# Dealing the first block's work over the steps of an LSTM by one table, with weights split in thirds and own tokens picked from the tiles

## The chip, the cores and the metric

The kernel runs as one program on the 8 cores of a Trainium2 chip (dies of cores 0 to 3 and 4 to 7). Each core has TensorE (PE), VectorE (DVE), ScalarE (ACT), GpSimd (POOL) and SyncE (SP), which here issues nearly all DMAs. The metric is device time in microseconds of the slowest core; the cores do not speak to each other.

## The reference

There are 4 sequences of 512 tokens with 256 features, and one condition vector for each. Four blocks follow one another, a conditioned layer and then a mixture of experts in each:

```
block 0: h = LN(cond); low-rank factors A, B = gelu(h @ w1) @ w2      (rank 8)
         y = x @ (base + A @ B^T) ; x1 = x + 0.5 * top-2-of-8 relu experts(y)
block 1: r = LSTM-like recurrence over the 512 tokens (256 units) of x1,
         then 2 shared + 2 of 8 routed gelu experts (256 -> 1024 -> 256)
block 2: tanh cell on the result, then top-2-of-8 linear experts
block 3: low-rank conditioned down/up layers (again factors of the condition),
         shared gated unit for all tokens, plus one of 8 gated experts
         for the tokens that index_b, index_t name
```

## The kernel before

**Who does what.** Two cores share a sequence. Both run its whole recurrence, which can't be divided, and each computes the experts of half of the tokens, its *own* ones. Tokens are dealt in three windows (0 to 230, 230 to 386, 386 to 512); of each, one core owns the first half and the other the second (115, 78 and 63 tokens).

**Step and slot.** The recurrence has 512 steps. In `step(t)` TensorE multiplies the hidden state, in two fp16 parts, by the recurrent weights in two fp16 parts; VectorE adds the pairs of columns (line 857); ScalarE takes tanh (606, 608); VectorE makes the cell (862); ScalarE takes tanh again (611); VectorE writes the hidden state (870 for the fp16 part H, 871 for the fp32 row). It is one chain through three engines. After each step stands a *slot*: a little of all other work, written behind that step in each engine's program. All engines count the same slots, and every engine works strictly in its own order, so what stands in a slot for VectorE is done before its part of the next step. Slot k means what stands behind step k.

**What the slots 0 to 229 hold.** `PLAN` gives each part a list of entries, one entry a slot, and `first` runs them:
- slots 0 to 71: tiles 1 to 3 of 128 tokens (tile 0 runs ahead of step 0). Each goes through block 0 and has 24 slots: xT (transpose), y0T (matmuls by the low-rank matrix, 12 of them in two slots), log0 and h0 (gate and experts' first product), rank0, tanh0, soft0, sum0, gate0 (choice of experts), g0T and h0T (transposes), out0 (13 matmuls in four slots), x1T, and eight times xp, the input part of the gates for the recurrence (matmuls, ScalarE line 643, VectorE line 980). Tile 1 has eight xq more, beside other entries, for the rest of tile 0.
- slots 72 to 112: the same block 0 without xp for the core's own tokens in three passes of 115, 78 and 63, from `x_own` in RXO, to give the rows RW that block 1 adds.
- slots 113 to 119: the late resident weights split into a high and a low fp16 part (`unit_hi` on ScalarE line 599, `unit_lo` on VectorE line 844), 512 columns a slot.
- slots 120 to 125: odd jobs: gains, the test of which own tokens the index lists name, and the product WhhT with condT (1767).
- slots 126 to 228: 12 weight sets of 4 units of 1024 columns, split by halves of 512 columns, one a slot: ScalarE the high part (770), VectorE the low part one slot later (1325). In two of three of these slots TensorE also multiplies a half row of the factors of block 3 (1361), 32 rows of 512 columns, for two matrices. Each matrix takes three more slots (`factor_bias`, `matrix_sum`, `matrix_lo`).

**Queues.** SP issues in the order of `RING`. Raw units land in a ring of three buffers; `load` waits until the unit three before is through (`raw_free`). Behind it come the factor rows that are due, each waiting for one of two HALF buffers to be free, and then `store` of the unit three before to `split_weights` in memory:

```python
while rows and SETS_A_FACTOR * rows[0] - 1 <= 2 * i:
    load_row(rows.pop(0))
if i >= RS:
    store(i - RS)
```

When all stores have landed SP reloads split sets for the chunks. A chunk is all of blocks 1 to 3 for one window's own tokens; chunk 0 fills the slots 230 to 385, chunk 1 those to 511, and chunk 2 runs behind the last step.

Of the kernel before, what the change touches and what calls it, by code (L numbers as in the profile page):

```python
# [9 lines left out]
ALU = mybir.AluOpType  # L10
# [19 lines left out]
R = 8  # L30
# [47 lines left out]
SETS_A_FACTOR = NEW * UPS // ((NPAIR - 1) * FUNITS)  # L78

SPLIT = list(range(SPLIT_NB, NEW)) + list(range(SPLIT_NB))  # L80

MATRIX_AT = {2 * SETS_A_FACTOR * FUNITS * w3: w3 for w3 in range(1, NPAIR)}
# [26 lines left out]
PARTS = [("tile", i) for i in range(TILES)] + [("own", q) for q in range(NQ)] + [("chunk", q) for q in range(NQ)]  # L109
# [38 lines left out]
def first_plan(tile, n, number):  # L148
# [4 lines left out]
    if 3 * n < 2 * P:  # L153

        plan[9:11] = [plan[9] + plan[10]]
        plan[1:3] = [plan[1] + plan[2]]
    if tile and number == 0:

        plan[5:8] = [one("tanh0") + one("soft0"), one("sum0"), h0[4:]]
    if tile and number == 1:  # L160
# [3 lines left out]
    if tile:  # L164
        plan += [one("x1T")] + [one("xp", u) for u in range(GC)]
    return plan
# [6 lines left out]
def chunk_plan(q):  # L173
# [36 lines left out]
    for e, name, i, cost in ((7, "bias3", 1, fp32 * D), (7, "bias3", 0, fp32 * D), (5, "g3T", 0, 2 * fp32 * n)):  # L210
# [13 lines left out]
PLAN = {_part: chunk_plan(_part[1]) if _part[0] == "chunk" else first_plan(_part[0] == "tile", P if _part[0] == "tile" else OWN[_part[1]], _part[1])  # L224
        for _part in PARTS}
# [34 lines left out]
def adaln_lstm_moe(nc, a, out, split):  # L260
    with ExitStack() as ctx:
# [11 lines left out]
        def early(i, at, n, rows=P):  # L273
# [15 lines left out]
        RWL = early(2, HW + (TILES + NQ) * D, D)  # L289
        DWH, DWL = sb("DWH", [P, NPAIR * C * D], F16), sb("DWL", [P, NPAIR * C * D], F16)  # L290
        HD = sb("HD", [P, 2 * C * R * R])
# [59 lines left out]
        f_fill, f_bias, dw_fill, dw_sum, dw_hi, dw_lo = (  # L351
            sem(n) for n in ("f_fill", "f_bias", "dw_fill", "dw_sum", "dw_hi", "dw_lo"))
        s_eq, s_in, s_gain = (sem(n) for n in ("s_eq", "s_in", "s_gain"))
        d_fill, d_hi, d_free = sem("d_fill"), sem("d_hi"), sem("d_free")
# [58 lines left out]
        def firsts(part):  # L413
            return TILES * (part[0] != "tile") + (NQ if part[0] == "chunk" else part[1])
# [15 lines left out]
        def piece(n, u, half):  # L430
            r, _ = ring("set", n * UPS + u)
            o, at = half * (RU // 2), u % 2 * RU + half * (RU // 2)
            t, i = EW[u // 2][n % SPLIT_NB], SPLIT[n] * UPS + u
            return RAW[r][:, o:o + RU // 2], t[:, at:at + RU // 2], t[:, HW + at:HW + at + RU // 2], GAIN[:, i:i + 1]
# [11 lines left out]
        def _(sp):  # L446
# [34 lines left out]
            for what, i in RING:  # L481
# [29 lines left out]
            for i in range(SPLIT_NB):  # L511
                sp.wait_ge(split_out[i], 16 * UPS * (NEW // SPLIT_NB))

# [30 lines left out]
        def _(g):  # L544
# [13 lines left out]
            for i in range(1, TILES):  # L558
                g.dma_start(RXL[i], a["x"][i * P:(i + 1) * P, :]).then_inc(x_in, 16)
            for q in range(NQ):  # L560
                g.dma_start(RXO[q][0:OWN[q], :], a["x_own"][OWN_AT[q]:OWN_AT[q] + OWN[q], :]).then_inc(x_in, 16)
            for q in range(NQ):
# [3 lines left out]
                G.tensor_tensor(SM[0:n, 5:6], SM[0:n, 4:5], PW[0:n, 0:1], ALU.pow).then_inc(p_out, 1)  # L566
                g.wait_ge(xn_row, q + 1)
# [6 lines left out]
        def _(act):  # L574
# [16 lines left out]
            def unit_hi(what, i, slot, piece_=RU):  # L591
                o, w, sc = (EARLY_UNITS if what == "early" else LATE_UNITS)[i]
                r, use = ring(what, i)
                act.wait_ge(raw_in[r], 16 * (use + 1))
                for k in range(0, w, piece_):
                    if k:
                        slot()
                    e = min(w, k + piece_)
                    A_.activation(WH[:, o + k:o + e], RAW[r][:, k:e], ACT.Copy, scale=sc).then_inc(w_hi, 1)
# [28 lines left out]
            def run(part, slot, stages):  # L628
                for items in PLAN[part]:
# [5 lines left out]
            def first(part, n, slot):  # L635
# [18 lines left out]
                })  # L654
# [1272 lines left out]
```

## Time and profile before

| what | value |
|---|---|
| median of 3 runs | 1222.38 us (1218.0 to 1227.96) |
| the profiled execution, whole | 1233.19 us |
| its span on the slowest core (core 0) | 1231.4 us |
| the other cores' spans | 1201.7 to 1223.2 us |
| PE / DVE / ACT busy, share of span | 87% / 72% / 47% |
| first write of a hidden state (step 0) | 60.1 us |
| granted TensorE clock from step 0 to step 511 | 0.50 |

A line of the profile names engine, line of the kernel, operation, and output<-inputs; x is a count of instructions, and what follows "<-" in brackets is what ended an engine's idle time. EW is the buffer in which raw units, rows and split sets all lie, so EW<-in_stream is a load of a set, EW<-in_factors one of a factor row. PE is busy nearly always in the table's sense, yet much of that is the recurrence's own small matmuls, which wait for the chain; the share alone doesn't tell what bounds.

### The profile page before, as it was taken

Reading aid. Unit: us, or ns where it says so; the run is one execution under the profiler, and the core shown is the slowest. Engines: PE = TensorE matmul, PEld = TensorE weight load, DVE = VectorE, ACT = ScalarE, POOL = GpSimd, SP = SyncE. Lnnn points to the kernel's source line nnn. Section 1 sums busy time; section 2 is a strip of 40 time slices with the busy share of each in tenths; the row PEclk is TensorE's granted clock in tenths of the full one; section 3 lists DMA queues with packets and bytes.
Section 4 is the critical chain, followed back from the end, with each engine's and each line's share of the span. In section 5 each row is a group of like instructions: output and inputs, shape, how many; then the busy total and the mean of one; then the engine's idle time right before and its main releaser. Section 6 shows DMA issues by size and latency. Waiting matters only on the chain.

```text
span 1231.4 us, 56196 instructions; the slowest of 8 cores (1201.7 to 1231.4 us)
## 1 busy us (share of the span) xinstructions
PE 1069.4 (87%) x22268; PEld 907.1 (74%) x22268; DVE 884.5 (72%) x6982; ACT 577.5 (47%) x3189; POOL 11.1 (1%) x26
## 2 busy tenths in 40 slices
PE   6599888998867888888999999998999998998865
PEld 2377777776644555557999999897899897877854
DVE  1677777777767777777777777777877677787345
ACT  2345445444545555554555555333556553334631
POOL 1000000000000000000000000000000000000000
PEclk9655555555555555555555555555555555555788
DMA  9400000001499979977232323101134442110740
GB/s 270 136 3 3 3 3 3 3 3 43 116 255 245 255 230 261 267 230 248 82 111 101 140 107 138 43 31 71 38 108 172 144 162 84 71 71 2 249 167 3
DMA packets 39733, 143.88 MB, mean 117 GB/s; under 512 B 4440, under 2 KB 5096, under 8 KB 31021
## 3 DMA queue, kind: packets, MB, share of 16 engines
q1 hardware_dynamic: 39197, 139.63, 35.9%
q8 instruction: 175, 2.87, 1.0%
q14 instruction: 89, 0.73, 0.2%
q0 software_dynamic: 272, 0.66, 0.2%
HBM read 114.84 MB, written 25.43 MB: 114 GB/s over the span
## 4 chain that ended last, share of the span: by engine, by line
PE 53%; DVE 17%; issue 11%; DMA 10%; ACT 8%; SPq 1%; DVEq 1%; POOL 0%; POOLq 0%
PE DP L1456 12%; DMA EW<-in_factors 8%; PE AP L1456 6%; PE LGA L1385 6%; PE LGA L1390 5%; PE LGB L1390 5%; PE LGB L1385 5%; PE LGO L1390 3%; PE LGO L1385 3%; DVE H L870 3%; ACT TC L611 3%; PE AP L1361 2%; DVE XP L980 2%; ACT TG L606 2%; DVE EW L1325 2%
## 5 line engine op out<-in xcount | busy, mean ns | idle before, releaser
L606 ACT ACTIVATE TG<-LGA 128x3 f32<-128x3 f32 x512 | 88.3, 172 | 491.1 <-DVE LGA L857 490.6
L1385 PE MATMUL LGA<-H,WL 128*128 128x1 f16 x3072 | 198.8, 167 | 38.2 <-DVE H L870 32.0
L1385 PEld LDWEIGHTS LGA<-H,WL 128*128 128x128 f16 x3072 | 161.3, 105 | 54.9 <-DVE H L870 49.4
L870 DVE SCALAR_TENSOR_TENSOR H<-TOG,TC 128x1 f16<-128x1 f32 x1024 | 141.6, 162 | 83.6 <-ACT TC L611 43.2
L1385 PE MATMUL LGB<-H,WL 128*128 128x1 f16 x3072 | 194.1, 165 | 0.4 <-issue 0.4
L611 ACT ACTIVATE TC<-DC 128x1 f32<-128x1 f32 x1024 | 161.9, 199 | 15.6
L857 DVE TENSOR_REDUCE LGA<-LGA 128x3 f32<-128x6 f32 x512 | 94.0, 184 | 97.5 <-PE LGA L1390 89.0
L1390 PE MATMUL LGA<-H,WH 128*128 128x2 f16 x3072 | 159.1, 167 | 2.8 <-issue 2.7
L1385 PEld LDWEIGHTS LGB<-H,WL 128*128 128x128 f16 x3072 | 161.1, 104 | 0.5 <-issue 0.5
L1390 PE MATMUL LGB<-H,WH 128*128 128x2 f16 x3072 | 153.1, 165 | 2.7 <-issue 2.7
L1398 PEld LDWEIGHTS LGA<-XP,IDH 128*128 128x128 f16 x512 | 66.9, 131 | 115.6 <-ACT TG L606 83.3
L862 DVE SCALAR_TENSOR_TENSOR WORK<-TG 128x2 f32<-128x2 f32 x1024 | 135.1, 157 | 20.4 <-ACT TG L606 7.4
L1456 PE MATMUL AP<-QH,EW 128*128 128x115 f16 (+2 forms) x960 | 126.5, 258 | 7.0 <-issue 7.0
L1456 PE MATMUL DP<-GH,EW 128*128 128x115 f16 (+2 forms) x960 | 124.6, 256 | 6.0 <-issue 6.0
L1385 PE MATMUL LGO<-H,WL 128*128 128x1 f16 x2048 | 125.6, 165 | 1.5 <-issue 1.5
L1390 PE MATMUL LGO<-H,WH 128*128 128x2 f16 x2048 | 125.6, 165 | 0.5 <-issue 0.5
L1390 PEld LDWEIGHTS LGA<-H,WH 128*128 128x128 f16 x3072 | 121.7, 105 | 3.5 <-issue 2.9
L1398 PE MATMUL LGA<-XP,IDH 128*128 128x6 f16 x512 | 102.6, 200 | 24.8 <-ACT TG L606 20.3
L1390 PEld LDWEIGHTS LGB<-H,WH 128*128 128x128 f16 x3072 | 121.6, 104 | 3.0 <-issue 3.0
L1361 PE MATMUL AP<-EW,HD 128*8 128x256 f32 (+1 forms) x156 | 81.6, 639 | 30.4 <-DMA EW<-in_factors 28.8
L1456 PE MATMUL DP<-GL,EW 128*128 128x115 f16 (+2 forms) x480 | 103.1, 256 | 1.6 <-issue 1.6
L1456 PE MATMUL AP<-QL,EW 128*128 128x115 f16 (+2 forms) x480 | 104.4, 257 | 0.0
(283 smaller groups left out, 2654.8 us busy)
## 6 DMA issues: line engine op xcount, KB each, us to landing
EW<-split_weights SPq DMA_DIRECT2D x66, 1024.0 KB, 7.7
EW<-in_stream SPq DMA_DIRECT2D x48, 512.0 KB, 7.0
split_weights<-EW SPq DMA_DIRECT2D x48, 512.0 KB, 8.8
EW<-in_factors SPq DMA_DIRECT2D x32, 256.0 KB, 8.0
EW<-in_factors SPq DMA_DIRECT2D x8, 512.0 KB, 13.4
EW<-in_resident SPq DMA_DIRECT2D x8, 512.0 KB, 13.8
EW<-in_tmpw SPq DMA_DIRECT2D x6, 256.0 KB, 9.6
EW<-in_resident SPq DMA_DIRECT2D x2, 256.0 KB, 13.9
```

The costliest lines, as they stand in the source:

```text
L606: A_.activation(TG[:, 4 * c:4 * c + 3], (LGA, LGB)[c][:, 8:11], ACT.Tanh, scale=1.0 / 128).then_inc(l_gate[c], 1)
L611: A_.activation(TC[:, c:c + 1], DC[:, c:c + 1], ACT.Tanh, scale=0.5).then_inc(l_tanh[c], 1)
L857: V.tensor_reduce(bank[:, 8:8 + m], bank[:, 0:2 * m].rearrange("p (m v) -> p m v", v=2), AX.X, ALU.add).then_inc(summed, 1)
L862: V.scalar_tensor_tensor(WORK[:, 2 * c:2 * c + 2], TG[:, 4 * c:4 * c + 2], 1.0, TG[:, 4 * c + 2:4 * c + 4], ALU.add, ALU.mult, accum_out=D ...
L870: V.scalar_tensor_tensor(h16[:, c, 0:1], TOG[:, c:c + 1], 1.0, TC[:, c:c + 1], ALU.add, ALU.mult).then_inc(l_hi[c], 1)
L980: V.scalar_tensor_tensor(xp_view(part, stage, pos, 1), dbank(part, stage, pos)[:, 0:to - at], LB0[:, m:m + 1], xp_view(part, stage, pos, 0 ...
L1325: ins = V.scalar_tensor_tensor(lo_, src, gain, hi, ALU.mult, ALU.subtract)
L1361: return PE.matmul(AP_[1][0:R, at:at + w], HD[:, o:o + R], src[:, at:at + w], start=row_ == 0, stop=row_ == C * R - 1 and at + w == 512)
L1385: ins = PE.matmul(bank[:, 2 * k:2 * k + 1], wh(WL, c, at + k), h[:, 2 * c:2 * c + 1], start=False, stop=False)
L1390: ins = PE.matmul(bank[:, 2 * k:2 * k + 2], wh(WH, c, at + k), h[:, 2 * c:2 * c + 2], start=False, stop=c == C - 1 and k == m - 1)
L1398: PE.matmul(bank[:, 0:2 * m], IDH[:, :], XP[:, o:o + 2 * m], start=True, stop=False)
L1456: return PE.matmul(dst, l_, r_, start=start and j == 0, stop=stop and j == 3 * len(terms) - 1)
```

## The change

1. **One table.** `opening_plan` deals all work of the first window over slots. Tiles' entries and other entries (10 late pieces, 5 odd jobs, 144 set pieces, 8 matrix steps) are two lists, each in its old order. Tile entries come when due: tile 1 up to gate0 in the first 9 slots, tile 2 done by slot 120, tile 3 by 226. An entry with no work on VectorE (the first slot of y0T, the first three of out0) takes another entry into the same slot; all else has a slot of its own. The table has 227 slots: late pieces in slots 1 to 21, odd jobs 23 to 28, set pieces 30 to 226, with one to two of them between two tile entries of tile 1, two or three in tile 2, four or five in tile 3. The xp entries of tile 1 lie in slots 22 to 47, of tile 2 in 92 to 116, of tile 3 in 183 to 220, none next to another.
2. **Thirds.** A unit is split by columns 0 to 352, 352 to 688 and 688 to 1024, one piece a slot, in place of halves. VectorE's low part follows in the next slot that holds other work.
3. **Own tokens picked.** The three own passes and their loads go. out0 writes the tile's rows in place. When a window's tiles are through, GpSimd copies both halves of the window's rows by DMA (nine copies), multiplies each by this core's 0 or 1 and adds them into RW. SP waits for that behind the last stores.
4. **Factors as columns.** For the two matrices of block 3 a factor row comes every fourth set piece, and TensorE multiplies its 128x128 fp32 blocks as the stationary operand by one column, two products a side, two sides a row. The result is copied, transposed by four small transposes, and then goes on as before.

The core of the diff:

```diff
+PIECES = (0, 352, 688, RU)
+ROW_EVERY = 4
+FREE_OF_VECTOR = ("y0T", "out0")
...
+    while tiles or other:
+        k = len(slots)
+        (n0, at0), (n1, at1) = next(((a, b) for a, b in zip([(0, 0)] + marks, marks) if k < b[1]), ((0, 0), (len(heavy), 1)))
+        due = done < n0 + (n1 - n0) * (k + 1 - at0) / (at1 - at0)
+        if tiles and (due or not other or tiles[0] in light):
+            t = tiles.pop(0)
+            done += t not in light
+            slots.append((t, other.pop(0) if t in light and other else []))
+        else:
+            slots.append((None, other.pop(0)))
...
-                    while rows and SETS_A_FACTOR * rows[0] - 1 <= 2 * i:
+                    while rows and ROW_EVERY * rows[0] <= NPIECE * i + 1:
...
             for i in range(SPLIT_NB):
                 sp.wait_ge(split_out[i], 16 * UPS * (NEW // SPLIT_NB))
+            sp.wait_ge(own_row, NQ)
...
+                g.wait_ge(r_row, rows_done(("tile", (WINDOWS[q][1] - 1) // P), 1))
+                        g.dma_start(dst[o:o + to - at, :], RXL[at // P][at % P:at % P + to - at, :]).then_inc(both_in, 16)
+                G.tensor_scalar(RXO[q][0:n, :], RXO[q][0:n, :], col("half", 1, 1)[0:n, :], None, ALU.mult).then_inc(own_sum, 1)
+                G.tensor_scalar(RW[q][0:n, :], RW[q][0:n, :], col("half", 1, 0)[0:n, :], None, ALU.mult).then_inc(own_sum, 1)
+                G.tensor_tensor(RW[q][0:n, :], RW[q][0:n, :], RXO[q][0:n, :], ALU.add).then_inc(own_row, 1)
...
-                    V.scalar_tensor_tensor(rw, dbank(part, "out0")[0:n, 0:D], IS, rx, ALU.mult, ALU.add).then_inc(d_free, 1)
+                    V.scalar_tensor_tensor(rows, dbank(part, "out0")[0:n, 0:D], IS, rows, ALU.mult, ALU.add).then_inc(d_free, 1)
...
+            behind = []
+            for tile, others in OPENING:
                 slot()
+                if tile:
+                    first(("tile", tile[0]), P, Slots(lambda t: None, 0), (tile[1],))
+                if others or not tile:
+                    for kind, k in behind:
+                        late_lo(*LATE_PIECES[k]) if kind == "late" else set_lo(*SET_PIECES[k])
+                    behind = [x for x in others if x[0] in ("late", "set")]
...
+            def factor_column(row_, src, side):
+                c, rr = divmod(row_, R)
+                for b in (C * side, C * side + 1):
+                    ins = PE.matmul(AP_[1][:, b * R + rr:b * R + rr + 1], src[:, b * P:(b + 1) * P], HID[:, C + c:C + c + 1],
+                                    start=row_ == 0 and b == 0, stop=row_ == C * R - 1 and b == 2 * C - 1)
```

## Rows read from the trace of the kernel before

**Rows 1.** The view of the cores: span and mean granted clock.

```profile
core 0: 1231.4 us, clock 0.538
...
core 2: 1203.7 us, clock 0.541
```

**Rows 2.** Line 871 (one per step), stretches: us, busy (x count), clock, DMA share, GB/s.

```profile
60.00:212.20 152.20, 11.19 (x72) 0.50 0.01 3
212.20:292.80 80.60, 6.37 (x41) 0.50 0.01 3
292.80:318.60 25.80, 2.02 (x13) 0.50 0.22 70
318.60:558.10 239.50, 16.04 (x103) 0.50 0.86 237
```

**Rows 3.** Timeline of VectorE, five places: start us, duration us, what it did.

```profile
92.50 0.26 DVE L870 SCALAR_TENSOR_TENSOR H<-TOG,TC 128x1 f16<-128x1 f32 x2 [0.19 <-ACT TC L611]
...
94.31 0.29 DVE L870 SCALAR_TENSOR_TENSOR H<-TOG,TC 128x1 f16<-128x1 f32 x2
...
96.82 0.25 DVE L870 SCALAR_TENSOR_TENSOR H<-TOG,TC 128x1 f16<-128x1 f32 x2 [0.19 <-ACT TC L611]
...
99.11 0.26 DVE L870 SCALAR_TENSOR_TENSOR H<-TOG,TC 128x1 f16<-128x1 f32 x2 [0.19 <-ACT TC L611]
...
114.71 0.29 DVE L870 SCALAR_TENSOR_TENSOR H<-TOG,TC 128x1 f16<-128x1 f32 x2
...
116.57 0.29 DVE L870 SCALAR_TENSOR_TENSOR H<-TOG,TC 128x1 f16<-128x1 f32 x2
...
305.15 0.32 DVE L870 SCALAR_TENSOR_TENSOR H<-TOG,TC 128x1 f16<-128x1 f32 x2 [0.19 <-ACT TC L611]
...
305.72 0.46 DVE L844 SCALAR_TENSOR_TENSOR WL<-EW,WH 128x290 f16<-128x290 f32 x1
...
307.03 0.29 DVE L870 SCALAR_TENSOR_TENSOR H<-TOG,TC 128x1 f16<-128x1 f32 x2
...
436.07 0.25 DVE L870 SCALAR_TENSOR_TENSOR H<-TOG,TC 128x1 f16<-128x1 f32 x2 [0.19 <-ACT TC L611]
...
438.83 0.29 DVE L870 SCALAR_TENSOR_TENSOR H<-TOG,TC 128x1 f16<-128x1 f32 x2
```

**Rows 4.** Timeline of VectorE in a step of the weight sets.

```profile
342.75 0.26 DVE L870 SCALAR_TENSOR_TENSOR H<-TOG,TC 128x1 f16<-128x1 f32 x2 [0.19 <-ACT TC L611]
...
343.26 0.74 DVE L1325 SCALAR_TENSOR_TENSOR EW<-EW,GAIN 128x512 f16<-128x512 f32 x1
343.92 0.16 DVE L857 TENSOR_REDUCE LGA<-LGA 128x3 f32<-128x6 f32 x1
...
344.76 0.26 DVE L870 SCALAR_TENSOR_TENSOR H<-TOG,TC 128x1 f16<-128x1 f32 x2 [0.19 <-ACT TC L611]
```

**Rows 5.** The waits, 318.6 to 558 us: total us, times, longest.

```profile
PE AP L1361 <- DMA EW<-in_factors: 28.8, 13, 5.1
...
ACT EW L770 <- DMA EW<-in_stream: 11.1, 9, 2.9
```

**Rows 6.** Line 871 on core 2, the stretch of the weight sets.

```profile
320.00:541.50 221.50, 16.01 (x103) 0.50 0.86 256
```

**Rows 7.** The page, DMA issues: count, KB each, median us to landing.

```profile
EW<-in_stream SPq DMA_DIRECT2D x48, 512.0 KB, 7.0
...
EW<-in_factors SPq DMA_DIRECT2D x32, 256.0 KB, 8.0
```

**Rows 8.** Groups by line on GpSimd, the whole span.

```profile
L568 POOL TENSOR_TENSOR RW<-RW,UT 115x256 f32<-115x256 f32 (+2 forms) x3 | 2.2, 721 | 7.6 <-DVE XN L1036 7.6
```

**Rows 9.** Timeline of TensorE in the slots of WhhT.

```profile
308.20 0.99 PE L1767 MATMUL AP<-COL,EW 128*128 128x1 f32 x4
...
310.07 0.99 PE L1767 MATMUL AP<-COL,EW 128*128 128x1 f32 x4
```

More of the change, by code:

```diff
@@ L106 @@
 GATE_AT = [0, 2, 6, 1, 3, 7, 4, 5]
-PARTS = [("tile", i) for i in range(TILES)] + [("own", q) for q in range(NQ)] + [("chunk", q) for q in range(NQ)]
+PARTS = [("tile", i) for i in range(TILES)] + [("chunk", q) for q in range(NQ)]
 def parts_of(stage, i, parts, cost=0.0):
@@ L413, in firsts @@
         def firsts(part):
-            return TILES * (part[0] != "tile") + (NQ if part[0] == "chunk" else part[1])
+            return TILES if part[0] == "chunk" else part[1]
         def diffs(part, n):
@@ L626, in a_split, with run @@
                 A_.activation(dst, TT[at % 2][:, 0:n], ACT.Copy).then_inc(ah, 1)
-            def run(part, slot, stages):
-                for items in PLAN[part]:
+            def run(part, slot, stages, entries=None):
+                for items in PLAN[part] if entries is None else [PLAN[part][j] for j in entries]:
                     slot()
@@ L633, in run, with first @@
                             stages[stage](i)
-            def first(part, n, slot):
+            def first(part, n, slot, entries=None):
                 def tanh0(_):
@@ L731, in _ @@
             for i in range(LEAD_UNITS):
[L732 removed]
+                unit_hi(i)
             matrix_hi(0)
@@ L935, in run, with first @@
                             after = after or stage in chained
-            def first(part, n, slot):
-                if part[0] == "tile":
-                    rx, rw = RXL[part[1]][0:n, :], RWL[0:n, :]
-                else:
-                    rx, rw = RXO[part[1]][0:n, :], RW[part[1]][0:n, :]
+            def first(part, n, slot, entries=None):
+                rows = RXL[part[1]][0:n, :]
                 def log0(_):
@@ L1328, in _ @@
+            slot()
+            for kind, k in behind:
+                set_lo(*SET_PIECES[k])
             for q in range(NQ):
@@ L1443, in gates_t, with run @@
                 ins.then_inc(d_fill, 1)
-            def run(part, slot, stages):
-                for items in PLAN[part]:
+            def run(part, slot, stages, entries=None):
+                for items in PLAN[part] if entries is None else [PLAN[part][j] for j in entries]:
                     slot()
@@ new lines, in _ @@
+            for tile, others in OPENING:
+                slot()
+                if tile:
+                    first(("tile", tile[0]), P, none, (tile[1],))
+                for kind, k in others:
+                    if kind == "misc":
+                        misc(k)
+                    elif kind == "row":
+                        h, side = divmod(k, 2)
+                        w3, row_ = divmod(h, C * R)
+                        if side == 0:
+                            pe.wait_ge(half_in[h % 2], 16 * (h // 2 + 1))
+                        ins = factor_column(row_, HALF[h % 2], side)
+                        if side:
+                            ins.then_inc(half_free[h % 2], 1)
+                        if row_ == C * R - 1 and side:
+                            PE.drain().then_inc(f_fill, 1)
+                    elif kind == "mat" and k % 4 == 1:
+                        factor_rows(k // 4)
+                    elif kind == "mat" and k % 4 == 2:
+                        matrix(k // 4)
```

343 lines of the change are left out of this document (168 added, 175 removed).

## Prediction, made before the changed kernel ran

> **What bounds the kernel now.** I read the cores first: the slowest has 1231.4 us, core 2 has 1203.7, at the same granted clock [rows 1]. The same program with the same work differs by 28 us between cores, so part of the time is waiting for something that the cores share. Then I counted steps. Every step of the recurrence writes its hidden state once (line 871), so the number of those instructions in a stretch is the number of steps in it. The first 229 steps split into four stretches [rows 2]: tiles 1 to 3, 72 steps in 152.2 us (2.11 a step); own tokens, 41 in 80.6 (1.97); late weights and small things, 13 in 25.8 (1.98); the weight sets, 103 in 239.5 (2.33). Together 498.1 us.
>
> What is a step worth when nothing is in its way? Two successive H instructions in a slot whose block work is only matmuls stand 1.86 us apart, 114.71 to 116.57 [rows 3]. 229 x 1.86 is 425.9, so the first window holds 72 us that are not the recurrence, and that is the ceiling of this change. After step 229 the chunks follow, which the change leaves alone.
>
> The 72 us have three causes. **Halves of 512 columns**: in a set slot VectorE writes H at 342.75, begins the low half of the split at 343.26, takes 0.74 us for it, and only then begins the reduction of the next gates, at 343.92; the next H is at 344.76, 2.01 us after the last [rows 4]. **Transfers**: 103 x 2.01 is 207.0, and the stretch has 239.5, so 32.5 us come on top. The waits name them: TensorE waited 13 times, 28.8 us, for landing of factor rows, ScalarE 9 times, 11.1 us, for sets [rows 5]. The two overlap in part, so they sum to more than what they cost. In that stretch the DMA engines are 0.86 busy at 237 GB/s, against 0.01 in the tiles and own tokens [rows 2]. Core 2 has the same share at 256 GB/s, and the same 103 steps take 221.5 us there [rows 6]. **Block work of its own slots**: the tiles' 152.2 less 72 x 1.86 is 18.3, the own tokens' 80.6 less 41 x 1.86 is 4.3.
>
> **Part 1, transfers spread.** What has to move: 48 loads of 512 KB [rows 7], 48 stores of as much, 30 factor rows of 256 KB, together 58 MB. Within the 207 us that the steps want, this is 281 GB/s, and the trace gives 237 to 256. So the stretch is bound by what the memory delivers. In the new table the 144 set pieces lie from slot 30 to slot 226, some 197 steps or 390 us: 149 GB/s on average, and where it is densest (four slots of five, 3.75 slots or 7.3 us for a unit of 1.05 MB and three quarters of a factor row) 170 GB/s. Both are under the rate seen. Of the 32.5 us the two matrix sequences keep some 2.5 (one of their steps, from H at 436.07 to H at 438.83, has 2.76 us [rows 3], 0.75 over a set step, and the others less), which leaves 30 of stalls. Lead: a load goes out when the unit three before it is through, six pieces before it is needed, at 1.25 slots a piece in the densest part 14 us, against 7.0 us median landing [rows 7]. A factor row goes out five to seven pieces ahead, 12 us at least, against 8.0. Before, its lead was six halves of 2.01, also 12 us, and did not do, with landing stretched by the full queues. I leave 1 us of stalls: minus 29.
>
> SP's queue keeps its order: a load, then the factor rows due, then the store. A row waits for HALF to be free two rows earlier, at piece 4h-7, while the load ahead of it waits for a piece that is through at slot of piece 3i-6 or later, which is not earlier, so the row's wait holds up nothing. The added wait for own rows stands behind all stores, with only the reloads of sets behind it; its last condition comes about after slot 173, some 55 steps or 105 us before.
>
> The Trainium skill, "HBM Reference", in its table of specifications, gives about 358 GB/s to each core when both of a pair stream. By that the 281 GB/s wanted would have fitted, and the waits would be of another kind than bandwidth (the second rival). The rows show 237 and 256 with engines 0.86 busy, and I go by them.
>
> **Part 2, thirds.** VectorE's low part with 512 columns takes 0.74 us [rows 4], the late one with 290 columns 0.46 [rows 3], 1.26 ns a column between the two; since they are not quite the same operation I take 1 ns a column from the larger, 0.58 us for 352 columns and 0.56 for 336 (by 1.26 it would be 0.54). When is it free? The 290-column piece begins at 305.72, has 0.46 us, and from H at 305.15 to H at 307.03 there are 1.88 us [rows 3]: 0.02 over the free step. Begun at H + 0.51, as in the set slot, a piece of 0.58 ends at H + 1.09, where the 0.46 of rows 3 ends at H + 1.03. The reduction starts 0.08 before a piece's end [rows 4], so at H + 1.01 against H + 1.17 with halves. I take 1.88 for the new piece; bounds 1.86 (it hides wholly) and 1.94 (all of the 0.06 later end counts). Before: 96 halves at 2.01, over the free step 14.4, and the six late halves some 1.2 of the 1.6 that their 13 steps have above 1.86 each. After: 144 + 10 pieces at 0.02, 3.1. Minus 12.5, bounds minus 15.6 and minus 3.3.
>
> **Part 3, own tokens.** Three passes, 41 slots, go: minus 4.3. Their slots become sets' slots, already counted. In exchange GpSimd issues nine small copies from the tiles' rows, and computes three operations for each window, nine in all, while nobody waits; its tensor_tensor on 115x256 has 721 ns [rows 8]. The first chunk needs the result at step 230; the last comes after slot 173. Three loads on GpSimd's queue go, none was waited for. VectorE's out0 writes in place, at the same cost.
>
> The Trainium skill, "SBUF — State Buffer", section "SBUF: two separate sides", says that GpSimd and VectorE share a pair of ports, and that a VectorE operation with two inputs in SBUF and a GpSimd operation that reads SBUF exclude each other. The split's low part has two such inputs. No row of before shows such a meeting.
>
> As a mechanism of this kernel: if each of the nine held VectorE for its whole 721 ns, the sum would be 6.5 us more. I take 0, with 6.5 as the other bound.
>
> **Part 4, tile stages set apart.** This part costs. The xp stages stood in a row: H to H 96.82 to 99.11, 2.29 us. The first of a row has 94.31 to 96.82, 2.51, after a step of 1.81 (92.50 to 94.31) [rows 3]; together 0.60 over two free steps where a later one has 0.43. Set apart, each of the 24 is a first: 21 x 0.17, plus 3.6 us (bounds 0, if the slot between takes up the delay, and 21 x 0.22, 4.6). All else of the tiles keeps its cost.
>
> **Part 5, columns in place of rows.** The factor products turn round: the fp32 factor block is now the stationary operand, two products of one column a side, 64 sides. The same form stands in the trace, WhhT with condT: four records in 0.99 us for two products, and from those of one slot to those of the next 1.87 us [rows 9]. It fits in TensorE's hole of a step. The old products were hidden too, so nothing is gained. Where a side falls in a slot that already has a filling stage (slots 82, 169 and 170: four or one product of out0), the hole is full and 0.9 to 1.0 comes on top: plus 2.8. Four small transposes before each matrix: VectorE and TensorE wait for each other across slots as before; plus 0.4.
>
> **Sum.** -29 -12.5 -4.3 +3.6 +3.2 = -39.0. The first window goes from 498.1 to 459, core 0 from 1231.4 to 1192. The profiled execution has 1233.2 with 1.8 around the span, so 1194 by its measure. The median of the runs lies 10.8 lower. If that difference is all in these stalls, the median goes to 1194 too; if none of it is, to 1183. The stalls are what differs most between cores, but not alone, so I take the middle: 1188, 2.8% faster.
>
> **Rivals.** *The first, half of the stalls remain* (eight cores pull at the same pace, and bursts of load, row and store meet): 15 us back, 1203. For it: 13 waits arose although the lead was 12 us. Against: the rate asked falls by 40% or more. Chance 0.15. *Second, all remain*, since they come from the time that one transfer takes rather than from the rate; the lead is no longer in the densest part than it was: 1188 + 29 = 1217, within 1%. Against it, core 2 does the same with 18 us less at a higher rate. Chance 0.07. *Third, slower*: the column products do not fit the hole. Place: 64 slots with a side. Price: at twice the 0.99 us, 63 us, 1251. It decides from 0.53 us beyond the hole in each (34 us), and by over 1% from 0.72. For it: the whole block passes through the load of weights, where eight columns did, and beside VectorE's piece. Against it, the row of the same form. Chance 0.04. *Fourth, the port*: 1194, inside the range, 0.04. *Fifth, the table does not keep ahead*: step 128 wants tile 1 (through in slot 47), step 256 tile 2 (slot 116), step 384 tile 3 (slot 220), 80 to 164 steps in hand, so the change does what it says; 0.02, no change. The forecast has the rest, 0.68.
>
> A time within 1% of before is about what a measurement of this kernel can't tell from no change. Faster by over 1% takes the forecast, the first and the fourth: 0.87. Same 0.09, slower 0.04. The range: below, 1183 less what I charged for pieces, xp, sides and stalls (10.5), 1172; above, the first rival's 1203 and a little of the price of pieces, 1207. It leaves out the second and third rival.
>
> **What would show it.** In the new trace the set slots have H to H of 1.88 and 1.86; waits for factor rows and sets are near nothing; DMA is near 150 GB/s between step 30 and step 227, where it was 3 before; L980's steps have 2.51 each; cores differ by less, since they stalled by 12 to 30 us. Step 229 comes near 519 us (60 + 459) in place of 558. Wrong it would be if waits for in_factors persist, if steps with a piece have over 1.94, or if the chunks' steps grow because the reloads of sets meet the last stores differently.

## The result, and the profile after

The change makes the kernel 2.6% faster: 1191.2 us (1190.4 to 1194.9, 6 runs) against 1220.2 (1216.9 to 1228.0, 6 runs), ratio 0.974, 95% interval 0.970 to 0.978. The profiled execution has 1194.9 us whole, its slowest core is now core 2 with a span of 1192.9, and the cores lie 15 us apart (from 1177.8) where they lay 30 apart. The view of the cores, to set against [rows 1]:

```profile
core 0: 1188.5 us, clock 0.541
...
core 2: 1192.9 us, clock 0.537
```

The line that is run once a step is now 939. The same view as in [rows 2] and [rows 6], for core 2, the first window (steps 0 to 229), and in it the stretch in which sets move, cut in two: us, busy (x count), clock, DMA share, GB/s.

```profile
59.20:517.65 458.45, 36.24 (x230) 0.50 0.45 132
...
125.00:300.00 175.00, 13.56 (x87) 0.50 0.50 145
300.00:517.65 217.65, 17.69 (x111) 0.50 0.50 150
```

The window of core 2 has 458 us, that of core 0 456.7 where it had 498.1. The clock is the same 0.50. What the DMA engines did in one stretch of 239.5 us at 0.86 busy they now do in 392 us at 0.50, at 145 to 150 GB/s, near the 149 that the table asks for. The waits of core 2 from the first set to step 229 (engine, line waited for: us, times, longest) hold no row or set any more; the longest entries after GpSimd's idle time are the recurrence's own:

```profile
ACT TG L678 <- DVE LGA L925: 156.4, 198, 2.1
PEld LGA L1457 <- DVE H L938: 29.6, 118, 0.5
```

The 28.8 and 11.1 us of [rows 5] have no counterpart on any core. The first line of the chain that ended last, where DMA had 10% of the span before, and the page's DMA issues, for [rows 7] (count, KB, median us to landing):

```profile
PE 62%; DVE 14%; issue 12%; ACT 8%; DMA 1%; SPq 1%; DVEq 1%; POOL 0%; POOLq 0%
...
EW<-in_stream SPq DMA_DIRECT2D x48, 512.0 KB, 4.9
split_weights<-EW SPq DMA_DIRECT2D x48, 512.0 KB, 6.2
EW<-in_factors SPq DMA_DIRECT2D x32, 256.0 KB, 5.5
```

The pieces, as VectorE's timeline of core 2 shows them (start us, us, what it did), against [rows 4]:

```profile
410.47 0.16 DVE L925 TENSOR_REDUCE LGA<-LGA 128x3 f32<-128x6 f32 x1
...
411.42 0.29 DVE L938 SCALAR_TENSOR_TENSOR H<-TOG,TC 128x1 f16<-128x1 f32 x2
...
411.97 0.58 DVE L912 SCALAR_TENSOR_TENSOR EW<-EW,GAIN 128x352 f16<-128x352 f32 x1
412.46 0.16 DVE L925 TENSOR_REDUCE LGA<-LGA 128x3 f32<-128x6 f32 x1
...
413.30 0.49 DVE L938 SCALAR_TENSOR_TENSOR H<-TOG,TC 128x1 f16<-128x1 f32 x2 [0.17 <-ACT TC L683]
```

The reduction begins 0.49 us after the piece, where it began 0.66 after a half, and the next H stands 1.88 after the last (the median over the 76 steps with nothing but a piece is 1.85 to 1.86). The 0.49 of the last line, where the two writes of H usually take 0.26 to 0.29, is no accident: GpSimd began a multiplication 0.06 us before it (more in experiments 8 and 9).

```profile
413.24 0.91 POOL L614 TENSOR_SCALAR RW<-RW,COL 78x256 f32<-78x256 f32 x1
```

**Where the time went**, over all eight cores (mean of each stretch of steps in the profiled executions, from one write of line 871 or 939 to another):

| stretch | before | after | difference |
|---|---|---|---|
| up to step 0 | 60.7 | 58.9 | -1.8 |
| steps 0 to 229 | 487.4 | 456.1 | -31.3 |
| steps 229 to 386 (chunk 0) | 313.7 | 316.3 | +2.6 |
| steps 386 to 511 | 254.3 | 254.1 | -0.2 |
| behind step 511 | 98.3 | 98.4 | +0.1 |
| within steps 0 to 229: waits of TensorE and ScalarE for rows and sets | 23.3 | 0.0 | -23.3 |

### The profile page after: what moved, and what is told of

Its sections match the earlier page's. It is cut to its first block, busy times and chain, and to the rows that moved or that the text cites. A ratio compares the mean times of both kernels' runs of the same rounds, so it can differ in the third digit from the quotient of the medians.

```text
span 1192.9 us, 56218 instructions; the slowest of 8 cores (1177.8 to 1192.9 us)
## 1 busy us (share of the span) xinstructions
PE 1051.9 (88%) x22273; PEld 951.0 (80%) x22273; DVE 880.6 (74%) x6976; ACT 588.7 (49%) x3225; POOL 22.9 (2%) x41
## 3 DMA queue, kind: packets, MB, share of 16 engines
q8 instruction: 174, 2.85, 1.0%
## 4 chain that ended last, share of the span: by engine, by line
PE 62%; DVE 14%; issue 12%; ACT 8%; DMA 1%; SPq 1%; DVEq 1%; POOL 0%; POOLq 0%
PE DP L1528 12%; PE LGA L1457 8%; PE LGA L1462 7%; PE AP L1528 6%; PE LGB L1462 6%; PE LGB L1457 6%; PE LGO L1462 4%; PE LGO L1457 4%; PE AP L1426 4%; DVE H L938 3%; ACT TC L683 3%; DVE XP L1045 2%; DVE LGO L925 2%; ACT TOG L680 2%; ACT XP L715 2%
## 5 line engine op out<-in xcount | busy, mean ns | idle before, releaser
L930 DVE SCALAR_TENSOR_TENSOR WORK<-TG 128x2 f32<-128x2 f32 x1024 | 138.1, 158 | 12.6 <-ACT TG L678 6.5
L1470 PEld LDWEIGHTS LGA<-XP,IDH 128*128 128x128 f16 x512 | 76.7, 150 | 51.4 <-ACT TG L678 40.6
L925 DVE TENSOR_REDUCE LGO<-LGO 128x2 f32<-128x4 f32 x512 | 91.4, 178 | 23.8 <-PE LGO L1462 7.6
```

What stands on the lines that cost most here:

```text
L925: V.tensor_reduce(bank[:, 8:8 + m], bank[:, 0:2 * m].rearrange("p (m v) -> p m v", v=2), AX.X, ALU.add).then_inc(summed, 1)
L930: V.scalar_tensor_tensor(WORK[:, 2 * c:2 * c + 2], TG[:, 4 * c:4 * c + 2], 1.0, TG[:, 4 * c + 2:4 * c + 4], ALU.add, ALU.mult, accum_out=D ...
L1470: PE.matmul(bank[:, 0:2 * m], IDH[:, :], XP[:, o:o + 2 * m], start=True, stop=False)
```

## The experiments

All intervals are 95% intervals of the ratio to the kernel before, run beside it on the same chip. "Window" is the mean over eight cores of the time from step 0 to step 229; the changed kernel has 456.1 there, and 455.7 when run again. Windows of kernels without waits agree between their cores within some 4 us, and repeat to 0.5 us in the mean, so differences of one microsecond can be read in them that the medians alone would not carry.

**1. The old pace.** Halves, one in every slot behind the tiles, which come first; a factor half row in two of three of them, matrices at the end: the order of before without the own passes. The table asks for the 281 GB/s of before; the reloads of sets wait for the matrices.

```diff
-PIECES = (0, 352, 688, RU)
-ROW_EVERY = 4
+PIECES = (0, 512, RU)
+ROW_EVERY = 3
...
-        if tiles and (due or not other or tiles[0] in light):
+        if tiles:
...
```

> The changed kernel with tiles first, and behind them the sets in halves of 512 columns, one a slot, at the old pace (slots 72 to 171, then 50 empty slots). Own passes stay away, factors stay columns. Theory (stalls come from the rate asked, 281 GB/s): waits for in_factors and in_stream come back, 12 to 30 us a core, and only the own passes' 4.3 us is won over the kernel before: 1216 us (1211 to 1221). Rival (taking the own passes out, or the columns, won the time): under 1205.

Measured: 1215.4 us (1212.4 to 1225.5, 10 runs), 0.997 [0.994, 1.001]. The window is 481.3, and the waits are back, 18.9 us a core in the mean and 9.6 to 28.0 between cores. On core 2, waits and landing:

```profile
PE AP L1428 <- DMA EW<-in_factors: 18.7, 13, 4.0
ACT EW L673 <- DMA EW<-in_stream: 6.1, 6, 1.6
```
```profile
EW<-in_stream SPq DMA_DIRECT2D x48, 512.0 KB, 7.1
...
EW<-in_factors SPq DMA_DIRECT2D x32, 256.0 KB, 7.7
```

Without the spreading and the thirds nearly nothing is left of the gain. Landing is 7.1 and 7.7, as in [rows 7].

**2. Halves in the new table.** The third piece of each unit is empty, and the order of everything stays.

```diff
-PIECES = (0, 352, 688, RU)
+PIECES = (0, 512, RU, RU)
...
```

> The changed kernel with the same table, but units split in halves of 512 columns and an empty third slot, so that pace and rate stay. Theory (the width of a piece costs 0.15 us a slot over the free step): 96 x 0.15 = 14.4 us more, 1205 us (1202 to 1209). Rival (the cost of halves was a matter of the full row of such slots, and hides beside an empty slot): 1191 to 1195.

Measured: 1202.4 us (1199.4 to 1202.5, 4 runs), 0.985 [0.979, 0.990]; no waits; window 467.0, so thirds are worth 10.9 us in this table. On core 4 a step with a half has 2.02 us, near the 2.01 of [rows 4]:

```profile
236.60 0.26 DVE L942 SCALAR_TENSOR_TENSOR H<-TOG,TC 128x1 f16<-128x1 f32 x2 [0.19 <-ACT TC L685]
...
237.11 0.75 DVE L916 SCALAR_TENSOR_TENSOR EW<-EW,GAIN 128x512 f16<-128x512 f32 x1
...
238.62 0.26 DVE L942 SCALAR_TENSOR_TENSOR H<-TOG,TC 128x1 f16<-128x1 f32 x2 [0.19 <-ACT TC L685]
```

Since this kernel differs from the first experiment by the order and the pace of sets and rows, with the halves in both, spreading is worth 481.3 - 467.0 = 14.3 in the mean although it pays for what is set apart (below); on the slowest core of the first experiment, 492.7 against 467.0, it is 25.7. This is its worth beside halves; beside thirds experiment 4 gives another.

**3. The old form of the factor products** in the new table, with thirds: the 128x8 block of the condition is stationary again, and 256 columns pass.

```diff
-                for b in (C * side, C * side + 1):
-                    ins = PE.matmul(AP_[1][:, b * R + rr:b * R + rr + 1], src[:, b * P:(b + 1) * P], HID[:, C + c:C + c + 1],
...
+                return PE.matmul(AP_[1][0:R, at:at + w], HD[:, o:o + R], src[:, at:at + w],
...
```

> The changed kernel with the factor products in their old form: eight columns stationary, 256 moving, no transposes. Theory: both forms fit in TensorE's hole, no change but 0.4 us for the matrix steps and up to 1 us in the three shared slots: 1191 us (1189 to 1193). Rival (the old form spills over a step of 1.86, which the set slots of 2.01 hid): 60 sides x 0.1 us or more, 1197 us or more.

Measured: 1194.2 us (1193.1 to 1196.9, 4 runs), 0.979 [0.973, 0.984]; window 460.8, plus 4.7 to 5.1. TensorE's timeline on core 4 in this kernel, a side and what comes after it:

```profile
257.04 1.02 PE L1422 MATMUL AP<-EW,HD 128*8 128x256 f32 x2
258.00 0.19 PE L1462 MATMUL LGA<-XP,IDH 128*128 128x6 f16 x1
```

and in the changed kernel, on the same core:

```profile
254.58 0.99 PE L1426 MATMUL AP<-HID,EW 128*128 128x1 f32 x4
255.43 0.17 PE L1470 MATMUL LGA<-XP,IDH 128*128 128x6 f16 x1
```

TensorE is at its next work 0.96 us after the beginning of a side in the old form, and 0.85 after it in the new one. The step has 1.97 in place of 1.86: the same 0.11. About 40 steps have it, 4.4 us in all, and two of the three shared slots have 2.85 in place of 2.45. Beside a third of a unit TensorE's hole is as narrow as that; beside a half, at 2.01, the old form was hidden.

**4. Tiles first, the sets dense behind them**, with thirds and columns. The sets then ask for 205 GB/s.

```diff
-        if tiles and (due or not other or tiles[0] in light):
+        if tiles:
```

> The changed kernel, thirds as they are, but all tile entries first and the set pieces behind them without a gap, slots 75 to 226. The rate asked is 58 MB in 152 slots, 205 GB/s, under the 237 to 256 seen; the lead of a load is 6 x 1.86 = 11 us, shorter than the 12 us of the kernel before. Theory (rate): stalls of at most 5 us, xp in a row gives 3.6 us, no filled slot shared with a factor side 2.3 us: 1186 us (1183 to 1192). Rival (lead or landing time): stalls of 12 to 30 us come back, 1203 to 1220.

Measured: 1185.4 us (1184.2 to 1188.2, 4 runs), 0.971 [0.966, 0.977], window 450.5, no waits. It is the fastest kernel here. The line of once a step in a dense stretch of core 0 shows that the rate asked was had:

```profile
250.00:500.00 250.00, 20.37 (x131) 0.50 0.70 205
```

A set lands in 4.8 us here (median, slowest core), and the lead of a load, 11 us, is shorter than the 12 us of before, so it was not a short lead that made the stalls. This kernel and that of experiment 1 both have the tiles first and the sets behind them without a gap; apart from where factor rows and matrices stand, they differ by thirds in place of halves, which take the rate asked from 281 to 205 GB/s by themselves. Their windows are 481.3 and 450.5. With thirds, then, dealing the sets between the tiles removes no wait that the thirds leave, and as this table does it, it costs some 5 us.

The small difference to the changed kernel asks for a second run of both, side by side (experiments 5 and 6).

**5. The changed kernel again, as the yardstick of the next three.**

> The changed kernel itself, run beside the next three so that all four share the chip and the runs of the kernel before: 1191 us (1189 to 1193), as measured.

Measured: 1191.2 us (1189.9 to 1194.2, 6 runs), 0.974 [0.970, 0.978], window 455.7.

**6. Tiles first, again.**

> The tiles of the two cores in the first slots of the table, everything after them, run a second time. One theory: the order of the table is worth something by itself, since a tile's slot that holds nothing else pays less for the work around it; then it is again 0.4 to 0.6% under the changed kernel of the same call, 1185 (1183 to 1188). The rival: the first difference came from the chip it ran on, and the two agree within 0.2%, 1189 to 1192.

Measured: 1186.6 us (1184.8 to 1191.3, 6 runs), 0.971 [0.967, 0.975], window 451.0. It lies 4.6 us under the changed kernel beside it, 0.4%, and its window 4.7 under. The order alone is worth that.

**7. What is set apart, put together again.**

```diff
-        if tiles and (due or not other or tiles[0] in light):
+        if tiles and (due or not other or tiles[0] in light or tiles[0][1] > 16):
+            if tiles[0] in light and other and len(other[0]) > 1:
+                slots.append((None, other.pop(0)))
+                continue
```

> The steps that set a tile's per-step inputs apart stand in a row behind the tile rather than spread over its stage, and a set's columns stay out of slots that are filled already; the rate of the loads is that of the changed kernel, 149 GB/s. If what remains over the bare step is in the spread steps (24 at 2.46 against 1.86, and three shared slots), 3.6 us by the fewer changes of kind and 2.3 by the shared slots go: 1185 to 1187. If the gain of the table with the tiles first came from elsewhere (an early finish of its tiles), 1190 or more.

Measured: 1187.1 us (1184.9 to 1189.3, 6 runs), 0.971 [0.967, 0.975], window 450.7, 5.0 under the changed kernel. VectorE's timeline of core 4, the once-a-step line where xp entries stand in a row: the first step from 240.77, two later ones from 243.23.

```profile
240.77 0.15 DVE L942 SCALAR_TENSOR_TENSOR HT<-TOG,TC 128x2 f32<-128x2 f32 x1
...
243.23 0.15 DVE L942 SCALAR_TENSOR_TENSOR HT<-TOG,TC 128x2 f32<-128x2 f32 x1
...
245.53 0.15 DVE L942 SCALAR_TENSOR_TENSOR HT<-TOG,TC 128x2 f32<-128x2 f32 x1
...
247.82 0.16 DVE L942 SCALAR_TENSOR_TENSOR HT<-TOG,TC 128x2 f32<-128x2 f32 x1
```

In the changed kernel each is a first one (the first two lines, core 4); and the step of slot 82 on core 2, where an out0 entry with four products meets a factor side, has 3.02 us (the last two):

```profile
243.12 0.15 DVE L939 SCALAR_TENSOR_TENSOR HT<-TOG,TC 128x2 f32<-128x2 f32 x1
245.59 0.16 DVE L939 SCALAR_TENSOR_TENSOR HT<-TOG,TC 128x2 f32<-128x2 f32 x1
```
```profile
226.24 0.16 DVE L939 SCALAR_TENSOR_TENSOR HT<-TOG,TC 128x2 f32<-128x2 f32 x1
...
229.26 0.15 DVE L939 SCALAR_TENSOR_TENSOR HT<-TOG,TC 128x2 f32<-128x2 f32 x1
```

So 2.46 and 2.47 for the first of a row, 2.29 for a later one: 21 of the 24 times 0.17 is 3.6 us. The three shared slots have 3.02, 2.45 and 2.45, 2.3 us over the free step. Both go, and the 5.0 measured answers to the 5.9 asked.

**8. Without the pick.**

```diff
-                G.tensor_scalar(RXO[q][0:n, :], RXO[q][0:n, :], col("half", 1, 1)[0:n, :], None, ALU.mult).then_inc(own_sum, 1)
-                G.tensor_scalar(RW[q][0:n, :], RW[q][0:n, :], col("half", 1, 0)[0:n, :], None, ALU.mult).then_inc(own_sum, 1)
...
-                G.tensor_tensor(RW[q][0:n, :], RW[q][0:n, :], RXO[q][0:n, :], ALU.add).then_inc(own_row, 1)
+                G.drain().then_inc(own_row, 1)
```

> GpSimd's two multiplications and one addition that pick a core's own rows are left out of each of the three stages; the own rows are then always those of the first half, so on four cores the per-step inputs are of the other tokens. The load, its wait and the store that follow stay. If the shared port costs what the slots around them show (steps 175 to 181 about 2 us over on every core), 1189 (1188 to 1190). If GpSimd's work beside VectorE is free, as the prediction took it, 1191.

Measured: 1189.2 us (1187.8 to 1191.2, 6 runs), 0.972 [0.968, 0.976], window 454.5, 1.2 under the changed kernel. This kernel leaves out the choice of own rows, so it serves to measure and computes something else. Its steps 175 to 181, beside which GpSimd picks for the second and third window, have 1.85 or 1.86 on seven cores (on core 3 one has 2.11); in the first run of the changed kernel one or two of them have 2.25 to 2.42 on every core. Together they have 1.2 us over the free steps in the mean (0.9 to 1.4), not the 2 of my expectation; step 18, beside the pick of the first window, has 2.05 in place of 1.85 on all cores. What happens in them is seen when GpSimd's timeline and VectorE's are laid side by side, core 2 of the changed kernel:

```profile
421.25 0.74 POOL L616 TENSOR_TENSOR RW<-RW,EW 63x256 f32<-63x256 f32 x1
```
```profile
421.32 0.69 DVE L939 SCALAR_TENSOR_TENSOR HT<-TOG,TC 128x2 f32<-128x2 f32 x1
```

Where nothing meets it, VectorE's write of the hidden state takes 0.155 us. Here it begins 0.07 after GpSimd's addition, takes 0.69, and ends with it. The Trainium skill, "SBUF — State Buffer", section "SBUF: two separate sides", says that the one who starts first has the shared pair of ports for its whole instruction. With this addition the trace agrees, 0.69 against 0.74.

**9. Forty-two multiplications more**, to see whether the cost goes with their number.

```diff
+                for again in range(8):
+                    G.tensor_scalar(RXO[q][0:n, :], RXO[q][0:n, :], col("half", 1, 1)[0:n, :], None, ALU.mult).then_inc(own_sum, 1)
+                    G.tensor_scalar(RW[q][0:n, :], RW[q][0:n, :], col("half", 1, 0)[0:n, :], None, ALU.mult).then_inc(own_sum, 1)
```

> The two multiplications by 0 or 1 that pick a core's own rows are done eight times in each of the three stages (42 more operations of GpSimd of some 0.9 us, 38 us of its time, beside VectorE's steps). If GpSimd's work holds VectorE up at the shared port, as the slots of the pick show, the 2 us of nine operations go up with their number: plus 5 to plus 15, 1196 to 1206. If the 2 us came from something else in those slots, 1191 to 1192.

Measured: 1192.4 us (1191.2 to 1193.7, 4 runs), 0.977 [0.969, 0.984], window 458.4: plus 2.5 in the window, 0.06 a multiplication. My plus 5 to plus 15 was wrong, and the median by itself can't be told from the rival's 1191 to 1192. The window can. GpSimd and VectorE, core 2:

```profile
430.42 0.91 POOL L615 TENSOR_SCALAR RW<-RW,COL 63x256 f32<-63x256 f32 x1
```
```profile
430.53 0.38 DVE L940 SCALAR_TENSOR_TENSOR HT<-TOG,TC 128x2 f32<-128x2 f32 x1
```

Beside a multiplication of 0.91 us VectorE's instruction is held for 0.22, not for what is left of it; it ends 0.42 before the multiplication does. Over all eight cores of this run no instruction of VectorE's that begins beside a multiplication takes over 0.27 us more than it usually does. The rule cited in experiment 8, the whole instruction, thus does not hold for the multiplication by a column. So the next two kernels go for the addition.

**10. Twenty-one additions more**, behind the three.

```diff
+                for again in range(7):
+                    g.wait_ge(own_add, 8 * q + again + 1)
+                    G.tensor_tensor(RXO[q][0:n, :], RXO[q][0:n, :], RXO[q][0:n, :], ALU.add).then_inc(own_add, 1)
```

> GpSimd's multiplications stay as they are, and behind its addition in each stage seven more of the same kind and shape follow, into a buffer that nothing reads afterwards (21 additions of some 0.74 us more). If it is the addition, which reads two operands, that holds VectorE for its whole length (an instruction of VectorE begun beside one took 0.69 us, in place of 0.155), each costs some 0.4 us: plus 5 to plus 12, 1199 (1196 to 1203). If an addition costs what a multiplication cost in the run with 42 more of them (0.06 us each), 1192 to 1193.

Measured: 1195.1 us (1193.6 to 1196.0, 4 runs), 0.979 [0.975, 0.983], window 459.4: plus 3.5, 0.17 an addition. That is nearly three times what a multiplication costs, and less than half of the 0.4 that I had expected: too high a price again. The rows of core 2 show that each of them holds VectorE:

```profile
423.19 0.75 POOL L616 TENSOR_TENSOR RW<-RW,EW 63x256 f32<-63x256 f32 x1
424.01 4.40 POOL L619 TENSOR_TENSOR EW<-EW 63x256 f32<-63x256 f32 x6
```
```profile
423.26 0.69 DVE L943 SCALAR_TENSOR_TENSOR HT<-TOG,TC 128x2 f32<-128x2 f32 x1
...
424.07 0.59 DVE L946 TENSOR_SCALAR TG<-DC 128x2 f32<-128x2 f32 x1
...
426.88 0.51 DVE L945 TENSOR_TENSOR H<-HT,H 128x2 f16<-128x2 f32 x1
```

but most of these instructions (the fp32 row, the low part, the next step's TG) don't stand on the chain of the step, whose next link begins only with the reduction.

**11. Without the three additions alone**, one line of experiment 8's edit; the kernel leaves out the sum of the two halves.

> The three additions alone are left out, and the six multiplications stay; the own rows are then the first half's, times 0 on four of the cores. If nearly all of the 2.0 us that the pick costs is in its additions, 1189 to 1190, as without the pick. If it is in the multiplications, 1191.

Measured: 1188.3 us (1188.3 to 1192.7, 5 runs), 0.975 [0.971, 0.978], window 455.0, 0.5 above the kernel without the pick and 0.7 to 1.1 under the changed one. Medians (1188.3, 1189.2 and 1191.2, the first from another chip) and windows, which repeat to 0.5, don't settle how the pick's 1.2 to 1.6 us divide. The single steps do better. Steps 175 to 181 have 1.2 and 1.0 us over the free steps in the two runs of the changed kernel, 0.5 without the additions and 0.0 without the pick; step 18 keeps its 2.05 without the addition. So some 0.6 us are in the additions and some 0.7 in the multiplications, about half each, and taken singly an addition costs about twice what a multiplication does.

**12. The rate, raised.** Each store is written twice more, to memory that nobody reads. SP issues three stores where it issued one, and whatever waited for a store waits for all three.

```diff
                 sp.dma_start(dst, src).then_inc(split_out[n % SPLIT_NB], 16)
+                for more in range(2):
...
+                    sp.dma_start(extra, src).then_inc(split_out[n % SPLIT_NB], 16)
```

> Each store of the split is also written twice to memory that nothing reads, so that about 108 MB instead of 58 move in the same slots: some 278 GB/s asked where the changed kernel asks 149. If the rate is what made the stalls of the kernel before, and the spreading of the transfers what took them away, the waits for sets and factor rows are back, and at the 245 GB/s that the kernel before got (between 237 and 256) the window is some 45 us longer: 1236 (1215 to 1255). If the stalls went for another reason (longer leads, smaller pieces), 1191 to 1200.

Measured: 1268.5 us (1265.4 to 1274.9, 4 runs), 1.041 [1.032, 1.049]. The expected 1236 is missed, above its range. The mean window is 506.6, plus 50.7 where I had asked for plus 45, but the slowest core decides, and they spread from 471.9 to 530.5 (the slowest core, then its window and that of core 2, us, busy, clock, DMA share, GB/s, then the landing of loads and stores):

```profile
core 0: 1263.3 us, clock 0.534
```
```profile
59.40:589.50 530.10, 35.59 (x229) 0.50 0.86 206
```
```profile
59.00:543.20 484.20, 35.63 (x230) 0.50 0.80 225
```
```profile
EW<-in_stream SPq DMA_DIRECT2D x48, 512.0 KB, 13.0
split_weights<-EW SPq DMA_DIRECT2D x48, 512.0 KB, 10.7
```

The waits of TensorE in core 0's window:

```profile
PE AP L1429 <- DMA EW<-in_factors: 19.1, 6, 5.1
...
PE LGO L1460 <- issue: 12.6, 7, 5.1
...
PE LGA L1460 <- issue: 10.4, 4, 4.3
PE LGO L1465 <- issue: 9.9, 5, 3.9
```

With the same slots and the same pieces, waits for data are back, rows first as before. But they are the smaller part: TensorE's and ScalarE's waits for rows and sets come to 11.2 us in the mean of the cores (0.0 to 35.5), and the window is 50.7 longer. There is a second kind that I had not thought of: "issue", in which TensorE stands still up to 5.1 us in the midst of the recurrence's matmuls and waits for nothing that the profile shows. Ten such groups, the three above and seven smaller ones, add up to 53.5 us on core 0, and the mean of the cores is 40.2; in the changed kernel it is 1.2 us on core 0 and at most 2.7 on any. Core 2 has no wait for data at all in this run, 27 us of "issue", and a window 25 us longer than core 2 of the changed kernel.

A likely reading is that TensorE's instructions, which come by DMA as well (the page lists two instruction queues), arrive late behind the data. No run took the instructions' own way apart, so that is argued, and the rate or the busy share alone can't be the reason. The kernel before, with 237 GB/s at the same 0.86, has nearly nothing of it in its window. On core 0 it is the following, and no other core has more:

```profile
PE LGB L1390 <- issue: 0.5, 1, 0.5
```

Experiment 1, which asks for the same 281 GB/s, has 0.0 to 2.0 us on seven cores and 9.3 on core 2. What is new in experiment 12 is three stores for a load. The Trainium skill, "Runtime: NRT & Kernel Launch", section "Instruction fetch mechanics", says that the fetch of the next block runs by the sequencer's own DMA queue while the present one is executed, and is mostly hidden; at 149 GB/s the trace agrees (1.2 us on core 0), and so does the kernel before at 237 (0.5), but at 206 to 225 with three stores for a load it does not, if these waits are such fetches.

## Why the prediction was right, and where it was not

The forecast was 1188 us, and 1191.2 was measured. Its first window was to go to 459 us; core 0 has 456.7, core 2 458.3. Step 229 was to come near 519; it comes at 515.6 and 517.6. The profiled execution was to have 1194 and has 1194.9. The sum came out nearer than its terms, which is partly luck: the pieces cost 3.1 us less than was charged for them and the stalls 1 less, the pick of the own rows 1.2 to 1.6 more.

**Transfers, minus 29: the waits went as forecast, but less of the change was needed for it.** Experiment 1, halves one a slot, brings them back; experiment 2 has the same halves at the table's pace and no waits, and experiment 4 has none with a lead shorter than before, so it is the pace and not the width of a piece or the lead. Experiment 12 raises the rate and brings back only 11.2 us of waits for data, beside a kind of wait that the kernel before didn't have, so it supports this step only in part. The 1 us that I left for stalls is 0.0. The 29 is the figure of the slowest core: in the mean of the cores the waits came to 23.3, and that they vanish is also why the cores now differ by less. What the prediction did not see is that thirds, one a slot, lower the rate asked to 205 GB/s by themselves, and that this is enough (experiment 4). The spreading between the tiles, to which it gave the 29, is not needed beside them. The two parts are not a sum: each alone removes the waits.

Nor do the 237 to 256 of [rows 2, 6] show a ceiling. They are means of whole stretches; for 60 us within its stretch, core 2 of the kernel before had more than the 281 that the prediction set against them:

```profile
450.00:510.00 60.00, 4.35 (x28) 0.50 0.94 291
```

No stalls at 205 asked and stalls at 281 asked is what the runs show; between them none was made, and why core 0 got 237 GB/s where core 2 got 256 no run shows. The about 358 GB/s a core of the Trainium skill, "HBM Reference", section "Specifications (TRN2)", weighed in the prediction, were not seen in any stretch read here.

**Thirds, minus 12.5: the mechanism right, the size near.** A piece costs 0.00 over the free step where I had taken 0.02 (3.1 us in all), and a half costs 0.15 as forecast. Measured alone in the new table the part is 10.9, since what stands between pieces (xp entries, 2.31 with halves at most places, 2.46 with thirds) takes some of it back.

**Own passes, minus 4.3, and GpSimd's nine operations at nothing.** The passes are gone. The zero was wrong: the pick costs 1.2 to 1.6 us of window (2.0 in the medians), by the port that was the fourth rival. Its mechanism is shown; its price of 6.5, all nine for their whole length, is four to five times too high: only the additions hold VectorE to their end, the multiplications for 0.27 at most, and only some meetings fall on the chain.

**Tile stages set apart, plus 3.6, and shared slots, plus 2.8: right.** Single steps have 2.46 (forecast 2.51), the shared ones have 2.3 us over the free step, and experiment 7 takes back 5.0 of the 6.4.

**"Nothing is gained" by columns: this step failed.** Against the kernel before it is true, since the old form was hidden behind a half's 2.01. But I costed the thirds as if any form fitted into 1.86. The old one doesn't: it has 1.97, and experiment 3 puts the difference at 4.7 to 5.1 us. The third rival asked the right question (does a side fit in the hole?) of the wrong form.

**Not in the sum**: 1.8 us less ahead of step 0, where three loads fewer stand at the start (argued only), and 2.6 us more in chunk 0, which the prediction had as a sign of being wrong (the chunks' steps grow) and charged nothing for. The latter is in a few steps; 237 has 3.34 us in the mean where it had 2.40, and TensorE waits 2.3 of them for "issue" on core 2, beside the reloads of sets, which now fall there. In experiment 1, which reloads earlier, that step has 1.86 and the stretch 313.3. But other steps differ both ways, and in experiment 12 it has 2.56, so this stays open.

**The step from the profile to the median** is where most of the 3 us come from. The profiled execution lay 10.8 us above the median of the three runs before, and I let half of that vanish. It is 3.7 above now, so some two thirds of the 10.8 vanished. Over all six runs of the kernel before the difference is 13.0; the median fell by 29.0 where the profiled time fell by 38.3.

## What to carry to other kernels

When a stretch waits for its transfers, count the megabytes and the time that the steps want, and lower the quotient by the cheapest means until the waits are gone. Here smaller pieces, wanted for another reason, did that as well, and the spreading on top of them only cost: an order that keeps like entries together (experiments 4, 6 and 7) gives back 0.4%. A part that is "hidden" is so against today's bound: when the same change lowers that bound, cost it against the new one. And work handed to GpSimd beside a chain on VectorE isn't free: look for VectorE's small instructions that end with one of GpSimd's.

## What the hardware showed that I had not expected

- GpSimd's addition of two buffers holds a small VectorE instruction until its end (0.69 us for 0.155), also one with a single input (0.59 for 0.16, experiment 10); its multiplication by a column, although longer (0.91), holds it for 0.22 in the lines shown and never over 0.27 in experiment 9. In the mean of a full row of them the recurrence pays 0.17 and 0.06 us each.
- With three stores for a load, at 206 to 225 GB/s and DMA engines 0.80 to 0.86 busy, TensorE stands still for up to 5.1 us without a wait that the profile names, 53.5 us on core 0; at 149 it did so for 1.2 there. The busy share doesn't tell it: at 237 GB/s and 0.86, with one store for a load, it was 0.5.
- A side of fp32 products leaves TensorE free after 0.85 us as four matmuls of one column, and after 0.96 as two of 256 columns, although the busy time of the two forms is nearly the same (0.99 and 1.02).
